# Four-stage decoder kernel: Pool clears a stage's semaphores inside the next stage, and lowers the recurrence's keys ahead of the last layernorm's powers

**Profiler page.** One profiled execution on the slowest core, in us unless ns is written; L12 is line 12 of the kernel. 1 busy time (PEld: TensorE's weight loads), 2 busy tenths in 40 slices (PEclk: granted clock), 3 DMA queues, 4 the chain that ended last, 5 costly groups with the idle time before them and its releaser, 6 DMA issues. The chain is left out here.

```text
span 2241.7 us, 29473 instructions
## 1 busy us (share of the span) xinstructions
PE 2061.6 (92%) x11179; PEld 1648.2 (74%) x11200; DVE 1074.3 (48%) x1815; ACT 850.4 (38%) x1706; POOL 427.8 (19%) x359
## 2 busy tenths in 40 slices
PE   8999999999999996899994899999679988899996
PEld 6888888888888885777883678878567777655664
DVE  2333333333333334677765442212264968889763
ACT  4333433433343333322221433222144554587442
POOL 3000300120020001111100122222212332344432
PEclk9999999999999998899997999999889999899998
DMA  4002001100200001110002322102040102260001
GB/s 188 19 19 102 26 21 42 70 19 19 94 19 19 19 19 75 57 38 19 19 19 95 125 83 76 66 10 75 27 167 1 39 1 94 95 220 25 19 20 38
DMA packets 25920, 123.12 MB, mean 55 GB/s; under 512 B 3632, under 2 KB 3696, under 8 KB 14576
## 3 DMA queue, kind: packets, MB, share of 16 engines
q1 hardware_dynamic: 23408, 113.59, 13.9%
q10 hardware_dynamic: 2432, 8.46, 1.1%
HBM read 107.29 MB, written 14.75 MB: 54 GB/s over the span
## 5 line engine op out<-in xcount | busy, mean ns | idle before, releaser
L60 PE MATMUL a_ring<-a_xT_h,a_w_h 128*128 128x512 f32 x512 | 208.5, 407 | 4.7 <-POOL a_w_l L157 3.1
L249 DVE COPY a_kT<-a_ring 128x512 f32<-128x512 f32 x64 | 44.3, 692 | 330.9 <-PE a_ring L62 314.9
L62 PE MATMUL a_ring<-a_xT_h,a_w_l 128*128 128x512 f32 x512 | 200.2, 391 | 0.0
L61 PE MATMUL a_ring<-a_xT_l,a_w_h 128*128 128x512 f32 x512 | 199.9, 390 | 0.0
L157 POOL TENSOR_TENSOR a_w_l<-a_w_raw,a_w_h 128x512 fp32r<-128x512 f32 x64 | 81.0, 1304 | 593.9 <-ACT a_w_h L163 593.8
L1090 DVE TENSOR_TENSOR c_act_m<-c_act_f,c_mask_rows 128x512 f32<-128x512 f32 x64 | 44.3, 692 | 225.6 <-ACT c_act_f L979 219.1
L922 POOL TENSOR_TENSOR c_act_l<-c_act_m,c_act_h 128x512 fp32r<-128x512 f32 x64 | 82.7, 1292 | 294.1 <-ACT c_act_h L981 294.1
L192 ACT ACTIVATE a_probs<-a_ps_s,a_negmax 128x128 f32<-128x128 f32 x256 | 90.8, 366 | 94.5 <-DVE a_negmax L256 94.5
L207 ACT ACTIVATE a_v<-a_ring 128x512 f32<-128x512 f32 x64 | 38.1, 599 | 218.8 <-PE a_ring L62 216.3
L1511 POOL TENSOR_TENSOR d_oT_l<-d_inv_o,d_oT_h 128x512 fp32r<-128x512 f32 x64 | 88.6, 1385 | 156.2 <-ACT d_oT_h L1654 155.9
L60 PEld LDWEIGHTS a_ring<-a_xT_h,a_w_h 128*128 128x128 f32 x512 | 96.4, 188 | 23.5 <-POOL a_w_l L157 6.8
(11 more groups left out here) (368 smaller groups left out, 5217.9 us busy)
## 6 DMA issues: line engine op xcount, KB each, us to landing
a_xT_raw<-in_xT_dram SPq DMA_DIRECT2D x16, 1024.0 KB, 4.8
a_w_raw<-in_w_attn_dram SPq DMA_DIRECT2D x12, 1024.0 KB, 9.9
f_raw<-in_w_ternary_dram SPq DMA_DIRECT2D x12, 1024.0 KB, 4.9
c_res<-in_w_ffn_dram SPq DMA_DIRECT2D x32, 256.0 KB, 3.2
c_mask_rows<-c_mask_dram ACTq DMA_DIRECT2D x16, 512.0 KB, 3.6
a_w_raw<-in_w_attn_dram SPq DMA_DIRECT2D x16, 256.0 KB, 6.1
acc<-in_x_dram SPq DMA_DIRECT2D x1, 4096.0 KB, 20.8
b_c_raw<-in_ctxT_dram SPq DMA_DIRECT2D x4, 1024.0 KB, 6.3
```

Source lines behind the costliest of these rows:

```text
L60: nc.tensor.matmul(out, st_h, mv_h, start=first, stop=False)
L61: nc.tensor.matmul(out, st_h, mv_l, start=False, stop=False)
L62: return nc.tensor.matmul(out, st_l, mv_h, start=False, stop=last)
L249: dve.tensor_copy(kT[:, j % 2], ring[2 * (j % 2) + 1][:]).then_inc(k_ready, 1)
```

**Timings so far.**

| | before |
|---|---|
| time, median of 3 runs | 2245.52 us (2242.0 to 2246.22) |
| the profiled execution's own time | 2243.58 us |
| its span in the profile | 2241.7 us |
| PE busy | 2061.6 us, 92% |
| VectorE / ScalarE / Pool busy | 48% / 38% / 19% |
| Pool's low parts in the ternary tiles (L1511), 64 of them | 88.6 us busy, 155.9 us idle before them, released by ScalarE |

**Computes.**

```python
x = _layernorm(x + _L0_attn_ref(x, w_qkv, w_out))            # softmax attention, 16 heads of 128       stage a
x = _layernorm(x + _L0_xattn_ref(x, ctx, Wq, Wg, bg, Wkv, Wo))  # linear cross attention, gated          stage b
x = _layernorm(x + _L0_ffn_ref(x, Wr, br, W1, W2))           # 4 of 16 blocks, gelu                     stage c
x = _layernorm(x + _L1_attn_ref(x, Wq, Wk, Wv, Wo, gamma, beta))  # causal, squared scores              stage d
x = _layernorm(x + _wkv(w, u, k=x, v=ctx))                   # recurrence over 128 positions            stage d
x = _layernorm(x + _L1_ffn_ref(x, W_g, W_u, W_d))            # ternary weights, silu gate               stage d
```

**Patch.** The block that clears a stage's semaphores is taken out for stages a, b and c. Their semaphores stay allocated for one stage longer, and Pool clears them inside the next stage's program: in stage b after the first group's context is split, in stages c and d after the constants are set. In stage d Pool clears 57 of the 103 semaphores in tiles 59, 60 and 61 of the ternary sublayer (20, 20 and 17), and a last block clears the 46 others. Besides, `lower_keys(t)` is moved ahead of the `ln4` power and `in_power`.

```diff
-def stage_memory(nc, ctx):
+def stage_memory(nc, ctx, held):
     used = []
-    def clear():
-        with nc.Block() as block:
-            @block.gpsimd
-            def _(gps):
-                for semaphore in used:
-                    gps.sem_clear(semaphore)
...
     def sem(name):
-        used.append(ctx.enter_context(nc.semaphore(name)))
+        used.append(held.enter_context(nc.semaphore(name)))
         return used[-1]
-    return sb, sem, clear
+    return sb, sem, used
+
+def clear_all(gps, semaphores):
+    for semaphore in semaphores:
+        gps.sem_clear(semaphore)
...
 # in self_attention, linear_cross_attention, blockwise_ffn and powered_wkv_ternary
-        ctx.callback(clear_semaphores)
...
 # linear_cross_attention, Pool
             ln_in.power_step(gps, 0)
             context_low(0)
+            clear_all(gps, old)
...
 # blockwise_ffn, Pool
             gps.memset(ones[:], 1.0).then_inc(ones_ready, 1)
+            clear_all(gps, old)
...
 # powered_wkv_ternary
+        done = [*S.values(), *w_loaded]
+        LAST = 59
...
+        def clear_rest():
+            with nc.Block() as block:
+                @block.gpsimd
+                def _(gps):
+                    clear_all(gps, [semaphore for semaphore in used if semaphore not in done])
+        ctx.callback(clear_rest)
...
             gps.wait_ge(const, CONSTS)
+            clear_all(gps, old)
...
                 if t < TG - 1:
                     ln3.power_step(gps, t)
+                    lower_keys(t)
                     if t:
                         ln4.power_step(gps, t - 1)
                         in_power(t - 1)
-                    lower_keys(t)
...
                 if n:
                     low(n - 1)
+                if n >= LAST:
+                    clear_all(gps, done[(n - LAST) * 20:(n - LAST) * 20 + 20])
...
 # decoder
+    held = [ExitStack() for _ in range(4)]
     with nc.sbuf_tensor("acc", [P, TG * TB, D], F32) as acc:
-        self_attention(nc, x_dram, xT_dram, w_attn_dram, acc)
-        linear_cross_attention(nc, ctxT_dram, w_cross_dram, bg_dram, acc, x1_dram)
+        used = self_attention(nc, x_dram, xT_dram, w_attn_dram, acc, held[0])
+        used = linear_cross_attention(nc, ctxT_dram, w_cross_dram, bg_dram, acc, x1_dram, held[1], used)
+        held[0].close()
...
```

More of the change, by code:

```diff
@@ L70, in make_identity, with self_attention @@
                       pattern=[[-1, P]], channel_multiplier=1).then_inc(ready, 1)
-def self_attention(nc, x_dram, xT_dram, w_dram, acc):
+def self_attention(nc, x_dram, xT_dram, w_dram, acc, held):
     with ExitStack() as ctx:
-        sb, sem, clear_semaphores = stage_memory(nc, ctx)
+        sb, sem, used = stage_memory(nc, ctx, held)
         w_raw = sb("a_w_raw", [P, 4, KT * D])
@@ L379, in _ @@
                     out_proj(3, range(TB))
+    return used
 class LayerNorm:
@@ L425, in apply, with linear_cross_attention @@
         return dve.tensor_scalar(out, row, self.moments[:, i, 0:1], self.rstd[:, i:i + 1], ALU.subtract, ALU.mult)
-def linear_cross_attention(nc, ctxT_dram, w_dram, bg_dram, acc, x1_dram):
+def linear_cross_attention(nc, ctxT_dram, w_dram, bg_dram, acc, x1_dram, held, old):
     with ExitStack() as ctx:
-        sb, sem, clear_semaphores = stage_memory(nc, ctx)
+        sb, sem, used = stage_memory(nc, ctx, held)
         K, V, Q, G, O = range(5)
@@ L827, in groups, with blockwise_ffn @@
     body(TG - 1, False, False)
-def blockwise_ffn(nc, w_dram, wr_dram, br_dram, x1_dram, x2_dram):
+def blockwise_ffn(nc, w_dram, wr_dram, br_dram, x1_dram, x2_dram, held, old):
     with ExitStack() as ctx:
-        sb, sem, clear_semaphores = stage_memory(nc, ctx)
+        sb, sem, used = stage_memory(nc, ctx, held)
         NC = 2 * NB // 4
@@ L1206, with powered_wkv_ternary @@
 ROUND = 12582912.0
-def powered_wkv_ternary(nc, x2_dram, ctxT_dram, w_dram, gamma_dram, beta_dram, wu_dram, w_row_dram, wt_dram, x4_dram, out_dram):
+def powered_wkv_ternary(nc, x2_dram, ctxT_dram, w_dram, gamma_dram, beta_dram, wu_dram, w_row_dram, wt_dram, x4_dram, out_dram, held, old):
     with ExitStack() as ctx:
-        sb, sem, clear_semaphores = stage_memory(nc, ctx)
+        sb, sem, used = stage_memory(nc, ctx, held)
         V, Q, K, O = range(4)
@@ L2335, in decoder @@
                                  for name in ("x1_dram", "x2_dram", "x4_dram"))
+    held = [ExitStack() for _ in range(4)]
     with nc.sbuf_tensor("acc", [P, TG * TB, D], F32) as acc:
-        self_attention(nc, x_dram, xT_dram, w_attn_dram, acc)
-        linear_cross_attention(nc, ctxT_dram, w_cross_dram, bg_dram, acc, x1_dram)
-    blockwise_ffn(nc, w_ffn_dram, wr_dram, br_dram, x1_dram, x2_dram)
-    powered_wkv_ternary(nc, x2_dram, ctxT_dram, w_powered_dram, gamma_dram, beta_dram, wu_dram, w_row_dram, w_ternary_dram, x4_dram, out_dram)
+        used = self_attention(nc, x_dram, xT_dram, w_attn_dram, acc, held[0])
+        used = linear_cross_attention(nc, ctxT_dram, w_cross_dram, bg_dram, acc, x1_dram, held[1], used)
+        held[0].close()
+    used = blockwise_ffn(nc, w_ffn_dram, wr_dram, br_dram, x1_dram, x2_dram, held[2], used)
+    held[1].close()
+    powered_wkv_ternary(nc, x2_dram, ctxT_dram, w_powered_dram, gamma_dram, beta_dram, wu_dram, w_row_dram, w_ternary_dram, x4_dram, out_dram, held[3], used)
+    held[2].close()
+    held[3].close()
 def kernel(**inputs):
```

**Predicted.** TensorE, 92% busy across most of the span, was taken as the bound, so only its standstills could shrink: 15.6 + 11.5 = 27 us, predicting 2218.5 us, between 2212 and 2227.

**Effect.** Faster: a run takes 1.3% less time than it did.

The changed kernel takes 2215.98 us (2212.66 to 2217.69, 4 runs) against 2245.87 us (2242.0 to 2247.64, 4 runs): 0.9867 of the time before, 95% interval 0.9855 to 0.9879, which is 29.9 us (27.2 to 32.6). Timed a second time, beside another set of runs of before, it took 2216.62 against 2244.87 us: 0.9875 (0.9859 to 0.989). The profiled execution took 2212.66 us.

A forecast was written before the change was run, and what follows sets the result against it.

The forecast's parts named there:

- The stage ends: Between the stages: nothing else runs while Pool clears semaphores, so 3.3 + 4.6 + 3.7 = 11.6 us go.
- The tail: End of the last stage: 57 semaphores are cleared earlier, in Pool's idle time, for 4.0 us more.
- The keys: Two turns of the last stage: keys no longer wait behind the powers; 5.1 to 6.8 us each, 10 to 13.6 us.
- The lower bound: Each of two turns: Pool's next work starts at 1820.4 instead of 1825.5, its scaling becomes the gate; 5.1 us.
- The sum: Whole kernel: 15.6 us from semaphore clears plus 11.5 from the keys make 27 us, about 1.2%.
- The forecast's way to no gain at all: Fetches/loads take back 11.6 us, VectorE the keys' gain, late clears 4.2 us: 2245.5 us; 0.04 within 0.2%, 0.02 slower.

**Why the prediction was right.**

The kernel got 29.9 us faster (2245.87 to 2215.98), for two causes that are visible apart in the traces. The larger one: Pool's clears of semaphores, during which every other engine stood still, no longer stand between the stages nor, for 57 of 103, at the end. That is 11.75 + 4.36 = 16.1 us. The other: in two turns of the last stage (a turn is its pass over one group of 512 tokens) Pool no longer writes the recurrence's keys (`lower_keys`) behind the powers of the last layernorm and of the ternary sublayer's norm, so that TensorE does not wait for the keys, and Pool starts its next scaling of values 5 us sooner. These turns went from 172 us (171.75 in the kernel before, 171.91 with the clears alone moved, 172.33 with the keys put between the two powers) to 161 (159.28 to 163.03 in five traces with the new order), 11 us on average. With the clears moved and the keys left in their old place the kernel took 2227.4 us against 2243.9; with the keys moved and the clears left, 2236.49 against 2243.9 and, timed again, 2234.66 against 2244.87.

- **The stage ends, forecast 11.6 us: measured 11.75.** The forecast carried 70 ns per semaphore and 0.56 us per block from two gaps over to the other two. The trace has the clears 71 to 77 ns apart, and an empty block put back in each place cost 0.34 to 0.80 us. The forecast also said that nothing else used this time. That held: with only the clears moved, all of it came back (the three stage ends took 3.01, 4.27 and 4.27 us, as in the whole change).
- **The tail, forecast 4.0 us: measured 4.36.** The 57 clears that went into three late tiles (from 2173.3, 2176.9 and 2180.5 us on) did not lengthen them: Pool's low parts there still follow every 3.6 us (2173.31, 2176.93, 2180.53, 2184.14), and from the power behind the last turn's attention to the last power of all, across the 64 tiles, it is 243.8 us in both kernels. The forecast's reason held only in part. It put the moved clears into Pool's idle time. But the 57 ran while Pool was computing its low parts, which took 1.26 or 1.27 us as the next one without clears did, and stage a's 39 (886.4 to 889.1) while Pool computed a power and split the context (from 885.89 to 892.77). So these cost nothing although Pool was busy.
- **The keys, forecast 10 to 13.6 us, counted as 11.5: 12.5 in the profiled pair, 11.0 on average over the kernels.** The lower bound, the 5.1 us by which Pool's next work starts sooner in each turn, was right, and for its reason: that scaling of values became the gate. (The keys were ready 6.2 us ahead of the power; the forecast had them ready 4.7 us ahead.) TensorE's own gain at the turn was larger than its wait: from the power to its first product with the values it took 14.40 us before (1817.68 to 1832.08) and 5.67 after (1801.87 to 1807.54), 8.73 less against a wait of 6.78. But Pool and VectorE did not follow: by the next scaling of values the gain was 20.57 - 15.35 = 5.2 us, near the 7.75 - 2.71 = 5.04 us by which Pool's first scaling came sooner behind the power. In the other turn it was 23.57 - 18.00 = 5.6 us. From Pool's first scaling to its second almost nothing changed: 12.82 us before (1825.43 to 1838.25) and 12.64 after (1804.58 to 1817.22). VectorE waits for Pool's entries in both, and Pool's second scaling waits for VectorE's norms. First before, then after:

```profile
1829.55 2.21 DVE L1837 TENSOR_TENSOR_SCAN d_p_ext<-d_decay,d_entry_v 128x516 f32<-128x516 f32 x1 [1.02 <-POOL d_entry_v L1480]
...
1838.25 1.90 POOL L1471 TENSOR_TENSOR d_v<-d_v,d_norms 128x512 f32<-128x512 f32 x1 [7.57 <-DVE d_norms L1799]
```

```profile
1808.54 2.20 DVE L1849 TENSOR_TENSOR_SCAN d_p_ext<-d_decay,d_entry_v 128x516 f32<-128x516 f32 x1 [1.59 <-POOL d_entry_v L1489]
...
1817.22 1.90 POOL L1480 TENSOR_TENSOR d_v<-d_v,d_norms 128x512 f32<-128x512 f32 x1 [7.57 <-DVE d_norms L1811]
```

- **The sum, forecast 27 us: 11.75 + 4.36 + 11.0 = 27.1.** The measured 29.9 us (interval 27.2 to 32.6; 28.25 by the medians of the second timing) is some 1 to 3 us more. That is not traced to the change, and its cause stays open: stretches of unchanged code differ by as much between the traces (stage a's last additions begin at 873.6 to 876.6 us, from stage b's first load to its last store it takes 322.4 to 324.3).
- **The forecast's way to no gain at all** did not come about. It had three parts. Loads or instruction fetches that had hidden beneath the clears were to come into view, but stage b took 322.5 us from its first load to its last store (322.6 before) and stage c 402.3 (403.2 before). The clears in the late tiles were to delay them, and did not. VectorE was to swallow the keys' gain, and this was half true: VectorE and Pool together took back 3.5 of TensorE's 8.7 us at the first turn.

Two windows show the first turn, from the power to the next turn's second scaling of values: span, busy us of PE, PEld, DVE, ACT and POOL, granted clock, DMA. Before, then after:

```profile
1817.68:1838.25 20.57, 13.79 (x141) 11.03 (x140) 13.87 (x21) 9.34 (x14) 12.67 (x11) 0.83 0.01 2
```

```profile
1801.87:1817.22 15.35, 13.53 (x148) 10.38 (x147) 13.55 (x21) 10.91 (x17) 7.78 (x7) 1.00 0.01 2
```

VectorE is busy for 13.55 of the 15.35 us that are left, and TensorE for 13.53. And the granted clock of TensorE is 1.00 instead of 0.83. Before, after 6.78 us without work, TensorE's first 128x512 products ran at the lower level, 1.2 GHz: a window over them has a granted clock of 0.50, and from 1831.13 us on it is 1.00. The window and one of the products:

```profile
1827.00:1829.00 2.00, 2.00 (x8) 1.61 (x7) 1.23 (x1) 1.91 (x4) 1.68 (x2) 0.50 0.00 0
...
1827.71 0.63 PE L61 MATMUL d_ring<-d_xT_l,d_w_h 128*128 128x512 f32 x1
```

The same product after the change:

```profile
1803.88 0.40 PE L60 MATMUL d_ring<-d_xT_l,d_w_h 128*128 128x512 f32 x1
```

So on TensorE the removed wait gave back the wait and the slow products behind it: from the first turned key to the first product behind the projection it took 5.61 us before (1825.52 to 1831.13) and 3.74 after (1802.77 to 1806.51). The forecast had not counted these 1.87 us, and they are most of the 1.95 us by which TensorE's 8.73 us exceed the wait of 6.78. The turn kept little of them: its gain of 5.2 us is 0.2 above the 5.04 of Pool's earlier scaling, which was its gate. The Trainium skill describes in "TensorE: Matmul & The Clock Gate", section "HAM oscillation — how this bites in real kernels", a kernel in which TensorE's wait for the DMA of its next operand throttles its clock, so that the next products start cold. This trace agrees, for a wait on Pool's keys in place of a DMA, with 0.63 us against 0.40.

**What to carry to other kernels.**

Housekeeping that runs alone between two stages cost its full time here, so price it by its count: two gaps with different counts give the price of one item and of the barrier. In an engine that works in order, put what another engine waits for ahead of any wait for something that comes later; then look for the next engine in line, since it sets how much of the wait is kept: here TensorE gained 8.7 us at a turn and the turn 5.2. And a shift of an operation by a few microseconds can put it beside another that slows it, as the keys between the two powers showed (6.65 us in place of 5.07): see what runs in the place where it lands.

**What the runs showed of the hardware.**

- Pool's clear of one semaphore took 44 ns, and one followed another every 71 to 77 ns; a block of its own with nothing in it cost 0.34 to 0.80 us between two stages.
- Pool's clears ran while an operation of Pool was under way, and did not lengthen it: 20 clears from 2173.3 to 2174.6 us beside a low part that took 1.27 us, as do those without clears.
- Pool's and VectorE's operations slowed each other. With the keys put between the two powers, Pool's four additions took 6.65 us beside VectorE's masking and 5.07 without it, and VectorE's two multiplications took 3.36 us instead of 2.29. The gain of 3 to 4 us expected of that order did not come: the keys started 1.7 us sooner and took 1.6 us longer. The Trainium skill states in "SBUF — State Buffer", section "Who interferes with whom", that a VectorE instruction with two inputs in SBUF contends with a Pool instruction that reads SBUF, and that issue order decides which of them waits. Both operations are of that kind here, and the times agree that they contend: one of VectorE's two took 2.28 us and the other 1.16, and of Pool's four the longest took 2.24 and the shortest 1.26. Which of them waited for which these rows do not show.
